# Four conditioned transformer blocks on one core: the modulation moved behind the turn, as a scale and a shift per channel

## The chip, the cores and the metric

One core of one Trainium2 chip runs the whole program. The metric is the device time of one execution in microseconds (us). Five engines work side by side, each through its own list in order: TensorE (PE in the rows, PEld for its weight loads), VectorE (DVE), ScalarE (ACT), GpSimd (POOL) and SyncE (SP), which issues the DMAs. They meet at semaphores.

## What is computed

Two items (B = 2) of 512 tokens with 144 channels go through three conditioned transformer layers and a rotation. The part that matters:

```python
mod = silu(c) @ w_adaln + b_adaln            # per item, 6 vectors of 144
sh_msa, sc_msa, g_msa, sh_mlp, sc_mlp, g_mlp = split(mod, 6)
h = _ln(x) * (1 + sc_msa) + sh_msa           # layer norm, then scale and shift per channel
qkv = h @ w_qkv + b_qkv
attn = softmax(q @ k.T * hd ** -0.5)         # 16 heads of 9
x = x + g_msa * ((attn @ v) @ w_proj + b_proj)
xn = _ln(x) * (1 + sc_mlp) + sh_mlp
x = x + g_mlp * mlp(xn)                      # layer 0: 4 experts, top 2; layers 1, 2: one MLP
...
x = x + ((x @ U) @ (R - 1)) @ U.T            # U: QR of P, R: matrix exponential of a skew matrix
```

## The kernel before

Tokens lie on partitions, four tiles of 128 per item (T = 4). A block is one layer of one item, six in all; each takes 64 steps (16 heads times four key tiles), and a step is one score matrix on PE (`s_bank`, L1383), its exponential on ACT (L786), and one score matrix for the row maximum of the next group of heads (`m_bank`, L1400; the maximum on DVE, L959). Every four steps follows a product with the values into `o_bank` (L1422): four matmuls side by side, each with 32 columns of weights.

All other work is woven into the steps. `stages(block)` lists it: `norm`, `qkv`, `proj`, `gate`, `mlp`, `mods` (the modulation vectors), `rotate`, `prep` (splitting weights on POOL). Each stage consists of slots; `BANKS_OF` says how many of the two `d_bank`s each slot takes and `ROOM` how many steps it gets. PE does a slot at the end of its step, the other engines at the start of their next. HEAD (the first norm and qkv) and TAIL (everything behind the last attention) are not woven into anything. A QR and a matrix exponential run beside it as the solver (`elim`, `lu` and others).

Every linear layer takes its tokens turned, channels on partitions, as four operands in reduced precision: `h_hi` and `h_lo` (channels 0 to 127 and what is lost in rounding them) and `h_d`, 96 rows that hold the last 16 channels three times, with a row of ones for the bias. A `norm` stage makes them, in three slots. It has four kinds: `msa` and `mlp` (layer norm with modulation, 12 in all), `o` (the attention result, 6) and `x` (the last x, 2). In slot 0 DVE takes the statistics (L999 to L936), scales the four tiles (L1018), and POOL multiplies and adds the modulation (`mod`, a row of channels copied over all partitions; L700, L701) and lays the last channels out (L704); for `o` POOL copies the attention result (L703). In slots 1 and 2 PE turns two tiles each, two transposes a tile (L1454, L1455), then ACT takes `h_hi` and `h_d` out of the banks (L798, L799) and DVE the remainders (L1027, L1030).

What sets the order: the lists above, and for SP `load_order()`, which sorts the loads by a step. An `item` load (weights for a `prep`) has the step `FIRST_SLOT` of an earlier `prep`, which is that of the next stage that has a slot. POOL is held by its own list alone, so it runs ahead of the steps until data is missing.

## Time and profile before

| | us |
|---|---|
| median of 2 runs | 917.59 (917.23 to 917.95) |
| the profiled execution: its own time | 917.12 |
| its span, first instruction to last | 915.1 |
| PE busy (share of the span) | 733.2 (80%) |
| DVE busy | 568.6 (62%) |
| ACT busy | 384.8 (42%) |
| POOL busy | 182.6 (20%) |

The span and what lies around it (2.0 us) make the execution's own time. Busy shares are means over the whole span; which engine the others wait for changes every few microseconds. Matmuls overlap in the pipeline, so their busy time is not the time that each adds; the distance from one start to the next is.

### The profile page before, as it was taken

The page shows a single profiled execution, that of the slowest core. Times are in us where ns is not written, and L with a number is a line of the kernel's source. Part 1 is how long each engine was busy: PE and PEld are TensorE (multiplying, and loading weights), DVE is VectorE, ACT ScalarE, POOL GpSimd, SP SyncE. Part 2 cuts the span into 40 slices and gives each one's busy share as a digit, 9 for nine tenths or more (in the row PEclk, how much of TensorE's full clock was granted, in tenths as well). Part 3 has the DMA queues.
Part 4 walks back from the last instruction along what each step waited for, and adds up shares of the span by engine and source line. Part 5 has one row for each costly group of instructions (what it writes and reads, how often), then busy time and mean ns, then how long its engine had stood idle before and what let it go on. Part 6 is the DMA issues. An engine that isn't in the chain of part 4 may idle for free.

```text
span 915.1 us, 11156 instructions
## 1 busy us (share of the span) xinstructions
PE 733.2 (80%) x3571; PEld 426.7 (47%) x3571; DVE 568.6 (62%) x1656; ACT 384.8 (42%) x690; POOL 182.6 (20%) x389
## 2 busy tenths in 40 slices
PE   6597889967987799688868876878886789979746
PEld 1353344434764445466445443545443455446325
DVE  3368786885218578832575687477787567784342
ACT  0221465434442555254245342436343356646511
POOL 6412012440132300231323003021003110030020
PEclk9955999988998799789887897979897889999957
DMA  3210100110111000012100000100000101000000
GB/s 88 70 35 6 32 14 17 44 31 13 44 38 55 1 24 12 13 33 66 47 4 17 9 12 12 33 1 12 13 12 12 33 1 25 17 7 1 13 1 13
DMA packets 22714, 21.23 MB, mean 23 GB/s; under 512 B 4831, under 2 KB 17015, under 8 KB 22658
## 3 DMA queue, kind: packets, MB, share of 16 engines
q1 hardware_dynamic: 22610, 20.52, 8.5%
q8 instruction: 29, 0.48, 0.2%
q14 instruction: 27, 0.22, 0.1%
q10 hardware_dynamic: 48, 0.02, 0.0%
HBM read 13.62 MB, written 0.61 MB: 16 GB/s over the span
## 4 chain that ended last, share of the span: by engine, by line
PE 55%; DVE 31%; issue 5%; POOL 4%; ACT 3%; SPq 1%; DMA 1%; DVEq 0%; POOLq 0%; ACTq 0%
DVE row_max L959 10%; PE m_bank L1400 9%; PE o_bank L1422 8%; PE d_bank L1537 7%; PE s_bank L1383 6%; PE d_bank L1483 3%; PE m_bank L1589 3%; PE m_bank L1409 2%; PE d_bank L1528 2%; DVE h_tok L1018 2%; PE d_bank L1530 1%; PE d_bank L1529 1%; PE d_bank L1454 1%; PE d_bank L1531 1%; PE d_bank L1440 1%
## 5 line engine op out<-in xcount | busy, mean ns | idle before, releaser
L786 ACT ACTIVATE probs<-s_bank 128x512 f32<-128x512 f32 x384 | 223.2, 598 | 380.5 <-PE s_bank L1383 378.4
L959 DVE TENSOR_REDUCE row_max<-m_bank 128x1 fp32r<-128x512 f32 x384 | 255.5, 686 | 124.3 <-PE m_bank L1400 117.9
L1400 PE MATMUL m_bank<-k_pad,q_t 128*128 128x512 f32 x348 | 170.7, 504 | 43.0 <-DVE row_max L959 13.1
L1383 PE MATMUL s_bank<-q_t,k_pad 128*128 128x512 f32 x384 | 168.9, 443 | 2.8 <-ACT probs L786 1.9
L1400 PEld LDWEIGHTS m_bank<-k_pad,q_t 128*128 128x128 f32 x348 | 70.3, 207 | 117.1 <-issue 38.5
L1422 PE MATMUL o_bank<-probs,v_aug 128*32 128x512 f32 x768 | 113.6, 666 | 1.3 <-ACT probs L786 0.7
L1383 PEld LDWEIGHTS s_bank<-q_t,k_pad 128*128 128x128 f32 x384 | 79.3, 207 | 23.9 <-ACT probs L786 12.1
L1537 PE MATMUL d_bank<-w,g_act 128*128 128x144 f32 (+1 forms) x480 | 61.8, 288 | 8.7 <-issue 8.7
L1537 PEld LDWEIGHTS d_bank<-w,g_act 128*128 128x128 f32 (+1 forms) x480 | 59.5, 190 | 14.4 <-ACT g_act L865 13.1
L700 POOL TENSOR_TENSOR h_tok<-h_tok,mod 128x144 f32<-128x144 f32 x48 | 24.0, 499 | 209.1 <-DVE h_tok L1018 209.1
L1589 PE MATMUL m_bank<-gram_rows,ident 64*64 64x208 f32 (+42 forms) x128 | 40.3, 403 | 16.8 <-DVE gram_rows L1190 16.2
L865 ACT ACTIVATE g_act<-d_bank 128x512 f32<-128x512 f32 (+1 forms) x60 | 35.3, 596 | 27.1 <-PE d_bank L1531 27.1
L1454 PE MATMUL d_bank<-ident,h_tok 128*128 128x128 f32 x80 | 26.8, 349 | 19.5 <-POOL h_tok L704 19.4
L1409 PE MATMUL m_bank<-ident_r,row_max 128*128 128x128 f32 x96 | 18.7, 326 | 28.9 <-issue 8.0
L703 POOL COPY h_tok<-o_tok 128x144 f32<-128x144 f32 x24 | 7.3, 306 | 165.9 <-DVE o_tok L977 165.9
L1528 PE MATMUL d_bank<-h_hi,ff_hi 128*128 128x512 f32 (+1 forms) x60 | 27.1, 451 | 16.6 <-ACT g_act L865 7.2
L1409 PEld LDWEIGHTS m_bank<-ident_r,row_max 128*128 128x128 f32 x96 | 15.4, 228 | 51.7 <-issue 30.5
L1218 DVE TENSOR_SCALAR s_sign<-m_bank 64x1 f32<-64x1 f32 x64 | 9.3, 146 | 43.9 <-PE m_bank L1589 43.3
L728 POOL TENSOR_TENSOR qs_tok<-qkv_tok,qs_tok 128x144 fp32r<-128x144 f32 x24 | 11.4, 476 | 122.1 <-ACT ks_tok L836 121.7
L1589 PEld LDWEIGHTS m_bank<-gram_rows,ident 64*64 64x64 f32 x128 | 14.2, 156 | 42.5 <-DVE gram_rows L1190 24.5
L966 DVE SCALAR_TENSOR_TENSOR q_t<-m_bank,q_t 128x512 fp32r<-128x512 f32 x24 | 16.6, 691 | 27.3 <-PE m_bank L1409 27.2
L1422 PEld LDWEIGHTS o_bank<-probs,v_aug 128*32 128x32 f32 x768 | 15.6, 111 | 35.7 <-issue 29.0
(244 smaller groups left out, 1152.9 us busy)
## 6 DMA issues: line engine op xcount, KB each, us to landing
k_pad<-k_t SPq DMA_DIRECT2D x96, 64.0 KB, 2.0
raw_a<-in_L_cond_w_dram SPq DMA_DIRECT2D x10, 288.0 KB
w<-in_L_cond_w_dram SPq DMA_DIRECT2D x10, 288.0 KB
w_rows<-in_L_cond_W_dram SPq DMA_DIRECT2D x8, 141.8 KB
raw_d<-in_L_cond_w_dram SPq DMA_DIRECT2D x30, 36.0 KB
x_tok<-in_x_dram SPq DMA_DIRECT2D x2, 288.0 KB, 4.2
w<-in_L_cond_W_fc_dram SPq DMA_DIRECT2D x2, 288.0 KB
raw_a<-in_L_cond_W_fc_dram SPq DMA_DIRECT2D x2, 288.0 KB
```

What stands on the lines that cost most here:

```text
L786: act.activation(probs[:, n % PROBS, :], s_banks[n % S_BANKS][:, :], ACT.Exp, scale=HD ** -0.5)\
L865: act.activation(g_act[rows, f, :], bk[rows, :], ACT.Gelu_apprx_tanh).then_inc(drained, 1)
L959: dve.tensor_reduce(row_max[:, grp % 2, t, MAXROW + 32 * j:MAXROW + 32 * j + 1], bk[:, :], AX.X, ALU.max).then_inc(drained, 1)
L1383: pe.matmul(s_banks[n % S_BANKS][:, :], k_pad[:, grp % PADS, j, kt * P:(kt + 1) * P], q_t[:, par, g, :], start=True, stop=True).then_inc(s ...
L1400: ins = pe.matmul(bk[:, :], q_t[:, par, g, t * P:(t + 1) * P], k_pad[:, grp % PADS, j, :], start=True, stop=True)
L1409: ins = pe.matmul(bk[:, t * P:(t + 1) * P], row_max[:, grp % 2, t, :], ident_r[:, :], start=True, stop=True)
L1422: ins = pe.matmul(o_bank[32 * j:32 * j + 32, :], v_aug[:, par, kt, at:at + 32], probs[:, (GRP * quad + j) % PROBS, :], start=(kt == 0), st ...
L1454: pe.transpose(a_bank[:, cols], h_tok[:, t, 0:P], ident[:, :])
L1483: ins = pe.matmul(bk[:, g * P:(g + 1) * P], src[:, (slot - 3) % 2, g * GRP:(g + 1) * GRP, :] .rearrange("p h w -> p (h w)"), ident_r[:, :] ...
L1528: pe.matmul(bk[0:n, :], ff_hi[:, i, c], h_hi[:, :], start=True, stop=False)
L1537: return pe.matmul(bk[:, t % 2 * C:(t % 2 + 1) * C], g_act[0:k, f, t * P:(t + 1) * P], w2[0:k, i, f, :], start=(f == 0), stop=(f == FT))
L1589: ins = pe.matmul(bk[0:S, j:j + src.shape[1]], ident[0:S, j:j + 1].to_broadcast([S, S]), src, start=True, stop=True)
```

## The change

- `mod` as rows is gone. `mods(l)` now makes shift and scale of both items as columns (a channel per partition) with 32 matmuls of two columns each; `gates(l)` makes the two gate vectors as rows, for both items, in a stage of its own.
- DVE stops at the statistics and one small product (`mean_by`). ACT scales the tokens (L824), in slot 1.
- PE turns all four tiles in slot 2. The 16 last channels are no longer laid out three times by POOL: three matmuls with 32 columns of weights write the three places of the bank.
- Scale and shift are applied as the turned tokens leave the bank: ACT makes `h_hi`, `h_d` and a full `h_full`, DVE makes `h_part` and `h_lo`, POOL the middle rows of `h_d`.
- `o` and `x` become a stage `lay` of one slot, in which PE turns the attention result and the last x where they lie.

```diff
 def stages(block):
     if block == 0:
-        out += [("norm", 1, "msa"), ("qkv", 1), ("prep", 1), ("prep", 2), ("mods", 1, 0), ("prep", 3)]
+        out += [("norm", 1, "msa"), ("qkv", 1), ("gates", 0), ("prep", 1), ("prep", 2), ("prep", 3)]
...
-HEAD = [("mods", 0, 0), ("mods", 0, 1), ("prep", 0), ("norm", 0, "msa"), ("qkv", 0)]
+HEAD = [("mods", 0), ("prep", 0), ("norm", 0, "msa"), ("qkv", 0)]
...
-BANKS_OF = {"prep": (), "mods": (2,), "norm": (0, 2, 0), "qkv": (2, 2, 0, 2, 2, 2, 2), "proj": (2,), "gate": (1, 0),
+BANKS_OF = {"prep": (), "mods": (1,), "gates": (2,), "norm": (0, 0, 2), "lay": (2,), "qkv": (2, 2, 0, 2, 2, 2, 2), "proj": (2,), "gate": (1, 0),
...
 # SyncE: load_order()
-    todo += [(LAST_SLOT[("mods", 1, 1)], ("ada", 2))]
+    todo += [(LAST_SLOT[("gates", l - 1)], ("ada", l)) for l in range(1, LAYERS)]
...
 # GpSimd: norm (its four multiplies, adds and copies per tile are gone)
+                pool.wait_ge(s["h_part_ready"], seen.next("modulated"))
+                pool.wait_ge(s["h_d_ready"], seen.next("norm"))
+                pool.tensor_tensor(h_d[32:64, :], h_part[32:64, :], h_d[32:64, :].bitcast(F32), ALU.subtract)\
+                    .then_inc(d_free, 1)
...
 # ScalarE: norm, slot 1 and slot 2
+                for t in range(T):
+                    act.activation(h_tok[:, t, 0:C], x_tile(b, t), ACT.Identity, scale=rstd[:, t:t + 1],
+                                   bias=mean_by[:, t:t + 1]).then_inc(s["h_tok_ready"], 1)
                 yield
+                act.wait_ge(s["h_turned"], T * seen.next("norm"))
+                act.activation(h_hi[:, :], a_bank[:, :], ACT.Identity, scale=scale, bias=shift)\
+                    .then_inc(s["h_hi_ready"], 1)
+                act.wait_ge(s["h_part_ready"], seen.n["modulated"])
+                act.activation(h_d[:, :], d_bank[0:DW, :], ACT.Identity, scale=mod_d[:, l % 2, v + 1, b:b + 1],
+                               bias=mod_d[:, l % 2, v, b:b + 1]).then_inc(s["h_d_ready"], 1)
+                act.activation(h_full[:, :], a_bank[:, :], ACT.Identity, scale=scale, bias=shift)\
+                    .then_inc(s["h_lo_full"], 1)
...
 # VectorE: norm, slot 0 (end) and slot 2
-                            ins = dve.tensor_scalar(h_tok[:, t, 0:C], tile, mean_var[:, t, 0:1], rstd[:, t:t + 1],
-                                                    ALU.subtract, ALU.mult)
+                dve.scalar_tensor_tensor(out=mean_by[:, :], in0=mean_var[:, :, 0], scalar=-1.0, in1=rstd[:, :],
+                                         op0=ALU.mult, op1=ALU.mult).then_inc(s["stats_ready"], 1)
...
+                dve.wait_ge(s["h_turned"], T * seen.n["norm"])
+                dve.tensor_scalar(h_part[32:64, :], d_bank[32:64, :], mod_d[32:64, l % 2, v + 1, b:b + 1],
+                                  mod_d[32:64, l % 2, v, b:b + 1], ALU.mult, ALU.add)\
+                    .then_inc(s["h_part_ready"], 1)
+                dve.wait_ge(s["h_hi_ready"], seen.n["norm"])
+                dve.wait_ge(s["h_lo_full"], seen.next("modulated"))
+                dve.tensor_tensor(h_lo[:, :], h_full[:, :], h_hi[:, :].bitcast(F32), ALU.subtract)\
+                    .then_inc(a_free, 1)
...
 # TensorE: mods, and the turn of norm and lay
+                for i, v in enumerate((0, 1, 3, 4)):
+                    for ada, c, first in ((ada_a, c_wide_a, True), (ada_d, c_wide_d, False)):
+                        pe.matmul(bk[:, B * i:B * (i + 1)], ada[:, v * C:v * C + P], c[:, :, 0], start=first,
+                                  stop=not first)
+                    for ada, c, first in ((ada_a, c_wide_a, True), (ada_d, c_wide_d, False)):
+                        for r in range(0, DW, 32):
+                            ins = pe.matmul(bk[r:r + 32, B * (4 + i):B * (5 + i)], ada[:, v * C + P:v * C + P + 32],
+                                            c[:, :, 0], start=first, stop=not first, skip_group_check=True)
...
-                    pe.transpose(a_bank[:, cols], h_tok[:, t, 0:P], ident[:, :])
-                    pe.transpose(d_bank[0:DW, cols], h_tok[:, t, P:P + DW], ident[:, :]).then_inc(s["h_turned"], 1)
+                    pe.transpose(a_bank[:, cols], tile[:, 0:P], ident[:, :])
+                    for r in range(0, DW, 32):
+                        ins = pe.matmul(d_bank[r:r + 32, cols], tile[:, P:P + 32], ident[:, :], start=True, stop=True,
+                                        skip_group_check=True)
+                    ins.then_inc(s["h_turned"], 1)
```

How the order moves, at the three places that matter. PE, the turn of the `mlp` norm of block 0 (woven into block 1). Before:

```order
L1383 MATMUL s_bank<-q_t,k_pad 128x512 [waits probs_ready]
L1454 MATMUL d_bank<-ident,h_tok 128x128 [waits h_tok_ready,d_drained1,d_drained0]
L1455 MATMUL d_bank<-ident,h_tok 96x128
L1454 MATMUL d_bank<-ident,h_tok 128x128 [waits h_tok_ready]
L1455 MATMUL d_bank<-ident,h_tok 96x128
L1400 MATMUL m_bank<-k_pad,q_t 128x512 [waits m_drained2,pad_in0]
```

And now:

```order
L1455 MATMUL s_bank<-q_t,k_pad 128x512 [waits probs_ready]
L1543 MATMUL d_bank<-ident,h_tok 128x128 [waits h_tok_ready,d_drained0,d_drained1]
L1545 MATMUL d_bank<-ident,h_tok 32x128 x3
L1543 MATMUL d_bank<-ident,h_tok 128x128 [waits h_tok_ready]
L1545 MATMUL d_bank<-ident,h_tok 32x128 x3
```

Four tiles now stand in one row where two did, and between the transposes stand matmuls 32 columns wide.

PE, the turn of the attention result of block 0, at the step in which the last group's result is turned (L1430 before, L1502 now). Before, the score matrices of two more steps stand between the two:

```order
L1430 MATMUL o_bank<-ident,o_t 128x128 x3
L1400 MATMUL m_bank<-k_pad,q_t 128x512 [waits m_drained0]
L1383 MATMUL s_bank<-q_t,k_pad 128x512 [waits probs_ready]
L1400 MATMUL m_bank<-k_pad,q_t 128x512 [waits m_drained1]
L1383 MATMUL s_bank<-q_t,k_pad 128x512 [waits probs_ready]
```

And now:

```order
L1502 MATMUL o_bank<-ident,o_t 128x128 x3
L1543 MATMUL d_bank<-ident,o_tok 128x128 [waits o_taken,d_drained0,d_drained1]
L1545 MATMUL d_bank<-ident,o_tok 32x128 x3
L1543 MATMUL d_bank<-ident,o_tok 128x128
L1545 MATMUL d_bank<-ident,o_tok 32x128 x3
```

PE now waits for DVE's division (`o_taken`) directly behind the turn that the division needs.

SP, the loads of the weights for `prep` 2 (`raw_a` and `raw_d` of `w`, item 2) and 3 (`w_qkv`, `w_proj`, item 3). Before, they stand ahead of 39 small loads of the skew matrix's rows:

```order
L576 DMA skew<-v_scratch 1x2x40
L514 DMA k_pad<-k_t 32x512 x8
L500 DMA raw_a<-in_L_cond_w_dram 128x576
L500 DMA raw_d<-in_L_cond_w_dram 16x576 x3
L500 DMA raw_d<-in_L_cond_b_dram 1x576 x2
L500 DMA raw_a<-in_L_cond_w_qkv_dram 128x432
```

And now behind all of them:

```order
L596 DMA skew<-v_scratch 1x2x2
L596 DMA skew<-v_scratch 1x2x1
L521 DMA raw_a<-in_L_cond_w_dram 128x576
L521 DMA raw_d<-in_L_cond_w_dram 16x576 x3
L521 DMA raw_d<-in_L_cond_b_dram 1x576 x2
L521 DMA raw_a<-in_L_cond_w_qkv_dram 128x432
```

The sort step of items 2 and 3 went from 50 to 70, because the `prep`s now stand behind the last slot of their block. On POOL, `prep` 2 and 3 still stand ahead of the `mlp` norm of block 0.

## Rows read from the trace of the kernel before

**Rows 1.** The page's chain that ended last, by engine.

```profile
PE 55%; DVE 31%; issue 5%; POOL 4%; ACT 3%; SPq 1%; DMA 1%; DVEq 0%; POOLq 0%; ACTq 0%
```

**Rows 2.** The chain of waits at one woven norm: start, duration (us), work.

```profile
202.08 1.62 DVE h_tok L1018 x4
...
204.89 0.77 PE m_bank L1589 x2
```

**Rows 3.** Groups: busy us, mean ns of one | idle before, and what ended it.

```profile
L1018 DVE TENSOR_SCALAR h_tok<-x_tok,mean_var,rstd 128x144 f32<-128x144 f32 x48 | 19.5, 468 | 0.4
...
L1027 DVE TENSOR_TENSOR h_lo<-d_bank,h_hi 128x512 fp32r<-128x512 f32 x20 | 13.7, 685 | 22.9 <-ACT h_hi L798 22.9
...
L798 ACT ACTIVATE h_hi<-d_bank 128x512 fp32r<-128x512 f32 x20 | 11.9, 596 | 32.8 <-PE d_bank L1455 32.8
...
L977 DVE TENSOR_TENSOR o_tok<-o_bank,o_rden 128x144 f32<-128x144 f32 x24 | 7.4, 308 | 0.8
```

**Rows 4.** Timeline of PE around one product with the values: start, duration.

```profile
161.49 0.40 PE L1383 MATMUL s_bank<-q_t,k_pad 128*128 128x512 f32 x1
161.81 1.06 PE L1422 MATMUL o_bank<-probs,v_aug 128*32 128x512 f32 x8
162.81 0.50 PE L1589 MATMUL m_bank<-gram_rows,ident 64*64 64x172 f32 x2
...
163.58 0.40 PE L1383 MATMUL s_bank<-q_t,k_pad 128*128 128x512 f32 x1
163.81 0.39 PE L1400 MATMUL m_bank<-k_pad,q_t 128*128 128x512 f32 x1
```

**Rows 5.** The chain of waits behind that norm.

```profile
206.38 1.87 PE o_bank L1422 x8
...
209.83 0.21 PE d_bank L1454
...
211.60 0.11 PE d_bank L1454
```

**Rows 6.** Timeline of PE at the gate of block 0.

```profile
217.49 0.27 PE L1364 MATMUL d_bank<-lay_hi,h_hi 128*128 128x4 f32 x1
217.62 0.25 PE L1365 MATMUL d_bank<-lay_hi,h_lo 128*128 128x4 f32 x1
```

**Rows 7.** Timeline of HEAD.

```profile
8.72 1.78 PE L1439 MATMUL d_bank<-ada_a,c_wide_a 128*128 128x432 f32 x2 [8.72 <-DVE c_wide_d L953]
...
23.49 0.94 DVE L999 BATCH_NORM_STATS2 stat<-x_tok 128x6 f32<-128x144 f32 x4
...
27.06 1.65 DVE L1018 TENSOR_SCALAR h_tok<-x_tok,mean_var,rstd 128x144 f32<-128x144 f32 x4
...
33.05 0.42 PE L1455 MATMUL d_bank<-ident,h_tok 128*96 128x128 f32 x1
```

**Rows 8.** Timeline of SP's queue.

```profile
160.66 0.58 SPq L500 DMA_DIRECT2D raw_a<-in_L_cond_w_dram  x1
...
175.26 18.63 SPq L576 DMA_DIRECT2D skew<-v_scratch  x32
...
196.43 4.12 SPq L576 DMA_DIRECT2D skew<-v_scratch  x7
```

**Rows 9.** Timeline of POOL: the end of `prep` 3.

```profile
187.02 1.40 POOL L679 TENSOR_TENSOR lay_d<-raw_d,lay_d 32x576 fp32r<-32x576 f32 x1
```

**Rows 10.** Stretches: length, busy us (instructions) of PE, PEld, DVE, ACT, POOL, granted clock, DMA share, GB/s.

```profile
200.00:211.00 11.00, 6.11 (x22) 3.30 (x23) 6.51 (x23) 1.19 (x2) 4.64 (x12) 0.54 0.13 37
...
731.00:736.00 5.00, 4.71 (x16) 3.67 (x16) 3.66 (x10) 1.79 (x3) 2.44 (x7) 0.50 0.00 0
...
468.00:478.00 10.00, 8.89 (x52) 6.06 (x52) 6.98 (x20) 6.22 (x13) 0.00 (x0) 1.00 0.00 0
```

**Rows 11.** Timeline of PE: first starts behind two idle times (in brackets).

```profile
468.21 0.27 PE L1615 MATMUL m_bank<-rot,skew_b 64*64 64x64 f32 x1 [2.67 <-DVE lu L1226]
...
731.29 0.35 PE L1589 MATMUL m_bank<-lu,ident 64*64 64x6 f32 x2 [3.22 <-DVE lu L1226]
```

More of the change, by code:

```diff
@@ L93, in stages @@
     if block == 1:
[L94 removed]
+        out += [("mods", 1)]
     if block == 2:
[L96 removed]
+        out += [("gates", 1), ("prep", LAYER_ITEM[2])]
     if block == 3:
[L98 removed]
+        out += [("mods", 2)]
     if 1 <= block < BLOCKS - 1:
         out += [("norm", block + 1, "msa"), ("qkv", block + 1)]
+    if block == BLOCKS - 2:
+        out += [("gates", 2)]
     if block == BLOCKS - 1:
[L102 removed]
+        out += [("lay", block - 1, "x"), ("rotate", 0)]
     return out
 def after_attention(block):
[L107 removed]
+    out = [("lay", block, "o"), ("proj", block), ("norm", block, "mlp")]
     if block // B == 0:
@@ L749, in solver @@
                     pool.partition_all_reduce(rs_norm[:, 1, :], rs_norm[:, 0, :], S, RMAX).then_inc(s["norm_out"], 1)
-            walk = {"norm": norm, "qkv": qkv, "mlp": mlp}
+            walk = {"norm": norm, "lay": lay, "qkv": qkv, "mlp": mlp}
             def side(todo):
@@ L879, in solver @@
                     act.activation(gram_rows[:, :], bk[0:S, 0:S + C], ACT.Copy).then_inc(drained, 1)
-            walk = {"norm": norm, "qkv": qkv, "gate": gate, "mlp": mlp}
+            walk = {"mods": mods, "norm": norm, "lay": lay, "qkv": qkv, "gate": gate, "mlp": mlp}
             def side(todo):
@@ new lines, in norm @@
+                b, l = blk % B, blk // B
+                v = 0 if kind == "msa" else 2
+                if kind == "msa" and blk < B:
+                    dve.wait_ge(x_in[b], 16)
+                for i in range(T):
+                    dve.bn_stats(stat[:, i, :], x_tile(b, i)).then_inc(s["dve_done"], 1)
+                done[0] += T
+                fill[0]()
+                dve.wait_ge(s["dve_done"], done[0])
+                for i in range(T):
+                    dve.bn_aggr(mean_var[:, i, :], stat[:, i, :]).then_inc(s["dve_done"], 1)
@@ L1292, in solver @@
                                             m_d[64:DW, b, :].bitcast(F32), ALU.subtract))
-            walk = {"mods": mods, "norm": norm, "qkv": qkv, "proj": proj, "gate": gate, "mlp": mlp,
-                    "rotate": rotate}
+            walk = {"mods": mods, "gates": gates, "norm": norm, "lay": lay, "qkv": qkv, "proj": proj, "gate": gate,
+                    "mlp": mlp, "rotate": rotate}
             def side(todo):
@@ L1441, in mods, with gates @@
+            def gates(l):
+                for b in range(B):
+                    bk, _ = take(ring)
+                    cols = lambda ada: ada[:, :].rearrange("p (v c) -> p v c", c=C)[:, 2:6:3, :]
+                    to = bk[:, 0:2 * C].rearrange("p (v c) -> p v c", v=2)
+                    pe.matmul(to, c_wide_a[:, b, :], cols(ada_a), start=True, stop=False)
+                    pe.matmul(to, c_wide_d[:, b, :], cols(ada_d), start=False, stop=True)\
                         .then_inc(s["mods_full"], 1)
@@ L1459, in norm, with lay @@
+            def norm(blk, kind):
+                if not h_ready:
+                    pe.wait_ge(s["ident_ready"], 1)
+                yield
+                yield
+                turn_tokens(blk, kind)
+                yield
+            def lay(blk, kind):
+                turn_tokens(blk, kind)
                 yield
@@ L1641, in solver @@
                 last[chain] = ready
-            walk = {"mods": mods, "norm": norm, "qkv": qkv, "proj": proj, "gate": gate, "mlp": mlp,
-                    "rotate": rotate}
+            walk = {"mods": mods, "gates": gates, "norm": norm, "lay": lay, "qkv": qkv, "proj": proj, "gate": gate,
+                    "mlp": mlp, "rotate": rotate}
             def side(todo):
```

236 lines of the change are left out of this document (129 added, 107 removed).

## The prediction

> **What bounds the kernel now.** I read the chain of waits first. Its shares by engine [rows 1] say that no engine bounds the whole: 55% of the span hangs on PE and 31% on DVE, in turns. Inside attention a step is a handover between the score matrices on PE and the row maximum on DVE; POOL and ACT hold 4% and 3%, so the multiplies and copies that the change takes from POOL are worth almost nothing by itself. What counts is where the woven stages make one of the two wait.
>
> Next, the same chain around one norm [rows 2]. DVE scales four tiles from 202.08 to 203.70, then does what stands behind them in its list, and PE starts again at 204.89. In all ten woven norms the four L1018 stand on the chain, and PE idles 3.2 us (the shortest, [rows 11]) to 6.0 us (here) in a row. Behind the norm PE is the later engine again and its starts follow one another on the chain [rows 5]. So: ahead of the turn DVE sets the time, at the turn and behind it PE does.
>
> The clock comes with this. In the stretch that holds this norm PE is busy 6.11 of 11.00 us and the granted clock is 0.54, so most of it runs at the lower level, 1.2 GHz [rows 10]; the next stretch runs at 2.4 GHz. The same transpose is 0.21 us from its successor at the lower level and 0.11 at the upper [rows 5].
>
> The sums below are against the profiled execution, 917.1 us (span 915.1 and 2.0 around it), 0.5 under the median of the two runs.
>
> **(a) DVE ahead of the turn.** Gone: four scalings, 1.62 us a norm [rows 2] (0.468 each by itself [rows 3]; they overlap). New: one product over 128x4, which I take at 0.2. Net -1.4, all of it on the chain, in ten woven norms: **-14**.
>
> **(b) The turn on PE.** Before, a tile is two transposes, 0.22 us at the upper level (0.42 at the lower) [rows 5]. Now it is one transpose, then three matmuls with 32 columns of weights. These are plain f32 products, which the trace shows as two records each (the two records of one product in [rows 7]). The nearest row is the product with the values [rows 4], which is also 32 columns wide and side by side. Its eight records take 1.00 us from the first start (161.81) to the next engine-wide matmul (162.81). It streams 512 columns and the new one 128, so what streams shrinks to a quarter. Two sets of four records that streamed at the pace of the 128-wide matmuls, 512 columns in 0.23 (163.58 to 163.81), would take 0.46. What is left, 0.54, is either slower streaming, which shrinks too, or a price for changing the shape, which does not. I split it: 0.36 for 128 columns, between 0.22 (nothing but streaming) and 0.6. Going in costs 0.09 more: the score matrix ahead of the product is 0.32 from it (161.49 to 161.81), against 0.23 ahead of a matmul of its own shape [rows 4]. New tile: 0.11 + 0.09 + 0.36 = 0.56, that is +0.34 at the upper level. At the lower, the same product took 1.87 [rows 5], and the same working gives 0.89, +0.47. A mean of 0.40 by four tiles is +1.6 a turn. Sixteen turns are woven (ten norms, six `lay`), so 26; part of it fills time in which PE would have waited for DVE, and I take 85%: **+22**, bounds +6 (0.11 more a tile, the change of shape free) and +30.
>
> **(c) Behind the turn.** Before, ACT takes `h_hi` (0.596) and then `h_d`, while DVE makes `h_lo` (0.685) [rows 3]. Now ACT makes `h_hi`, `h_d` and `h_full` in a row, and only then may DVE subtract: 2.5 to 2.8 us against 2.0, +0.6 to +0.8 in ten norms, while PE has score matrices to do. POOL's new subtraction over 32x512, which I scale from the 1.40 of 32x576 [rows 9] to some 1.3, ends at about the same time. I take half: **+4** (0 to +8). Behind it in ACT's list stand the exponentials, and PE waits for those. No row of before has an activation with a scale and a shift per channel. The Trainium skill ("ScalarE: Activation LUTs", on the price of an ACTIVATE) says that each pointer operand of 128x1 adds about 93 ns; by that, seven activations with two such operands each would add about 1.3 us a norm, and an estimate of the total by the page is about 943 if half of it shows; no run here shows it yet.
>
> **(d) Scaling on ACT.** Four small activations stand directly ahead of the turn, a step earlier in most norms than PE needs them. I take +0.3 in ten: **+3** (0 to +6).
>
> **(e) `lay` for the attention result.** PE turns it in the step of the last group, so it waits for DVE's reciprocal and product (0.31 [rows 3], 0.25 for the first by the same scale, and the handover): 0.7 by five, **+3.5**. Before, POOL's copies and two steps lay between.
>
> **(f) Modulation vectors, woven.** Before, two layers in 16 products of 432 columns, each 1.78 us at the lower level [rows 7] and half of that at the upper: 14 us. Now six gate rows of 288 columns, 1.2 each (7.1), and twice 32 products with two columns, 64 records. The nearest rows are the gate's matmuls of four columns, 0.13 apart [rows 6]: at most 8 plus the changes of shape, and 3.5 if three narrow ones run side by side; I take 5.5. Together 18: +4 on PE, -1 on DVE: **+3** (-1 to +8). The Trainium skill ("TensorEngine Tiling (Array Packing)", Instruction Overhead) puts the floor of a small matmul at about 60 cycles, which is far under the 0.13 of the row; an estimate by the page makes this term 8 us smaller, 929 in all.
>
> **(g) Weights for `prep` 2 and 3.** Their loads now stand behind the skew loads, which hold SP's queue for 18.6 and 4.1 us [rows 8]; item 2 was issued at 160.66, and I put it at about 179. POOL needs 27.8 us from that issue to the end of `prep` 3 (187.02 + 1.40 [rows 9]). It would be free at 207, and only then does the new step of the `mlp` norm of block 0 on POOL (the middle rows of `h_d`) come: it ends at 208, where PE wants it near 201.5. PE then waits at the gate. **+6.5**, from 0 (the queue is quicker than that) to +12.
>
> **(h) HEAD.** Nothing covers it. The vectors took from 8.72 to 22.65 (16 records by 0.87 [rows 7]); now 64 records at the lower level, 4.5 to 14, taken as 8.8: -5. From the scaling (27.06) to the end of the turn (33.47) POOL's rows paced it [rows 7]: 6.4, and now 4.4: -2. Behind the turn +0.7. **-6** (-2 to -10).
>
> **(i) TAIL.** DVE's scaling goes, POOL's copies go, the turns grow: **-1.5**.
>
> Sum: -14 + 22 + 4 + 3 + 3.5 + 3 + 6.5 - 6 - 1.5 = +20.5, so **937 us**. A measurement of this kernel tells about 2% from no change: 899 to 936. The forecast lies on that edge.
>
> **Rivals.** *The turn is cheap* (25%). The narrow matmuls start a few ns apart and the price in (b) is only streaming; then (b) is +6, and (f) loses 3: about 918, and 910 to 926 with the spread of the rest. For it speaks that the records in [rows 4] overlap almost wholly; against it the 1.00 us that the two sets take all the same.
>
> *The clock stays up* (12%): the other side, not slower. Behind the stall of 6.0 us and behind the one of 3.22 PE runs at the lower level (0.54 and 0.50), behind the one of 2.67 at the upper (1.00) [rows 2, 10, 11]. With 1.4 less ahead of the turn, five of the ten stalls (3.9, 3.4, 4.0, 3.2 and 3.5) come out at 2.6 and less. Behind each stood some 6 us of PE work at the lower level, so each gives back about 3, -15 in all: 922 on top of my own sum, 903 if the turn is cheap as well, 912 between the two. It decides if the five stretches vanish and the waits behind the turn (c) stay short; these are the ones that speak against it, since they grow by what (c) adds and may bring a stretch of their own.
>
> *The loads cost more* (15%). If SP's queue puts item 2 behind later loads too, or `prep` 3 waits longer, PE stalls at the gate by 12 and more, with a stretch at the lower level behind it, and (c) and (d) come out at their upper ends: 945 to 955.
>
> My own case has 48%.
>
> **How the numbers follow.** The range takes the four cases in: 910 leaves out the low end of the second rival, 953 the last of the third. Faster than 899 needs the clock and a cheap turn at once and more: 0.09. Slower than 936: the third rival and somewhat more than half of my own case, 0.45. Within 2%: 0.46.
>
> **What would show each step.** (a) PE idles 1 to 1.5 us less ahead of each norm. (b) A tile of the turn takes 0.5 to 0.6 us from one transpose to the next; 0.35 and less is the first rival. (c) DVE's `h_lo` starts 2 us and more after the last turned tile. (e) An idle time of 0.5 to 1 us ahead of the `lay` transposes. (g) Item 2 is issued at about 179 and PE waits at the gate of block 0 for POOL; if POOL is there first, the term is nothing. (h) HEAD's first statistics start near 18.4 instead of 23.49. The clock rival shows as fewer stretches near 0.5. I am wrong in sign if (b) stays near its lower bound, since all that is left on the other side is (c) to (g).

## The result and the profile after

The changed kernel took 984.45 us, the median of 11 executions (973.27 to 988.55), beside 932.28 us for the kernel before on the same chips (10 executions, 917.23 to 944.00). The ratio is 1.070, 95% interval 1.0644 to 1.0755; executions of either kernel fall into a faster and a slower group, and the ratio compares the means of the faster groups, 983.1 and 918.7 us. The forecast was 937 with a range to 953: the sign was right, and the slowdown about three times as large against the execution that the sum was made against (979.4 against 917.1 us, +62.3). Executions of one program lie up to 38 us apart (912.58 to 950.39 for the kernel before, over all rounds), and the kernel before was profiled at the lower end, so each variant below is read by its ratio first and by its trace second.

The head of the page of the changed kernel: the span, then busy time, share and instructions of each engine; and below it the chain of waits by engine, as in [rows 1].

```profile
span 977.6 us, 12149 instructions
...
PE 794.4 (81%) x4139; PEld 458.0 (47%) x4139; DVE 551.1 (56%) x1606; ACT 418.2 (43%) x750; POOL 131.1 (13%) x206
...
PE 61%; DVE 27%; ACT 5%; issue 5%; POOL 0%; DVEq 0%; ACTq 0%; POOLq 0%
```

PE was busy 733.2 of 915.1 us before and 794.4 of 977.6 now. Its idle time is therefore 181.9 before and 183.2 now: nearly all of the +62.5 is busy time of PE. I divided that time by what it was spent on, each matmul counted from its start to the next start or its own end: the turns went from 27.9 to 54.8 us (+26.9), the modulation from 28.3 to 23.3 (-5.0), and **everything else, the same matmuls in the same number, from 676.9 to 716.3 (+39.4)**. One group of the page, of the kernel before and of the changed one, shows the last item: the product with the values, busy us and mean ns of one.

```profile
L1422 PE MATMUL o_bank<-probs,v_aug 128*32 128x512 f32 x768 | 113.6, 666 | 1.3 <-ACT probs L786 0.7
```

```profile
L1494 PE MATMUL o_bank<-probs,v_aug 128*32 128x512 f32 x768 | 125.6, 732 | 8.4 <-DVE o_tok L1025 7.0
```

These are the same 768 records, 10% longer. The clock does that. Behind 100 us the clock record of the trace has 19 stretches at the lower level before, 177 us in all, and 30 now, 248 us. (The expectations below count from the first record on: 225 and 299 us.) Within these stretches the matmuls that the change does not touch were at work for 109.5 us before and for 189.5 now, 80 us more. At the lower level they take nearly twice as long (0.36 us from one 432-column matmul to the next, 0.20 at the upper), so by that estimate 36 to 40 us of the 80 are the clock's, which is close to the whole +39. The stretch around the `mlp` norm of block 0, answering to [rows 10] (the same columns):

```profile
199.00:203.00 4.00, 1.77 (x6) 0.78 (x6) 3.59 (x11) 1.00 (x3) 3.15 (x11) 1.00 0.00 0
203.00:227.00 24.00, 20.95 (x81) 12.59 (x81) 11.69 (x36) 8.85 (x16) 5.92 (x6) 0.50 0.11 28
```

Before, the lower level held from 200.8 to 211.1, and PE worked for 6.2 of these 10.3 us. Now it holds 24 us, and PE works for 21 of them.

The turn itself, first in HEAD at the lower level, then in the `msa` norm of item 0's second layer at the upper (timeline of PE, answering to [rows 5] and [rows 7]):

```profile
20.80 0.48 PE L1543 MATMUL d_bank<-ident,h_tok 128*128 128x128 f32 x1
21.21 0.65 PE L1545 MATMUL d_bank<-ident,h_tok 128*32 128x128 f32 x6
21.79 0.48 PE L1543 MATMUL d_bank<-ident,h_tok 128*128 128x128 f32 x1
...
300.01 0.33 PE L1543 MATMUL d_bank<-ident,h_tok 128*128 128x128 f32 x1
300.27 0.42 PE L1545 MATMUL d_bank<-ident,h_tok 128*32 128x128 f32 x6
300.62 0.33 PE L1543 MATMUL d_bank<-ident,h_tok 128*128 128x128 f32 x1
```

A tile is 0.99 us at the lower level and 0.61 at the upper, where it was 0.42 and 0.22.

Behind that last turn stands what the prediction priced too low. The timeline of all engines:

```profile
301.96 0.78 ACT L832 ACTIVATE h_hi<-d_bank,mod_a 128x512 fp32r<-128x512 f32 x1 [1.71 <-PE d_bank L1545]
...
302.85 0.69 DVE L1006 TENSOR_REDUCE row_max<-m_bank 128x1 fp32r<-128x512 f32 x1 [2.70 <-PE m_bank L1472]
303.57 0.80 DVE L1082 TENSOR_SCALAR h_part<-d_bank,mod_d 32x512 f32<-32x512 f32 x1
304.41 0.77 ACT L835 ACTIVATE h_d<-d_bank,mod_d 96x512 fp32r<-96x512 f32 x1 [1.67 <-DVE h_part L1082]
305.09 0.76 ACT L837 ACTIVATE h_full<-d_bank,mod_a 128x512 f32<-128x512 f32 x1
305.35 1.26 POOL L715 TENSOR_TENSOR h_d<-h_part,h_d 32x512 fp32r<-32x512 f32 x1 [32.03 <-ACT h_d L835]
...
305.95 1.21 DVE L1087 TENSOR_TENSOR h_lo<-h_full,h_hi 128x512 fp32r<-128x512 f32 x1 [1.58 <-ACT h_full L837]
...
308.06 1.22 PE L1472 MATMUL m_bank<-k_pad,q_t 128*128 128x512 f32 x2 [4.84 <-DVE gram_rows L1262]
...
309.50 0.56 PE L1436 MATMUL d_bank<-lay_hi,h_hi 128*128 128x432 f32 x1
309.86 0.56 PE L1437 MATMUL d_bank<-lay_hi,h_lo 128*128 128x432 f32 x1
```

Read it from above: DVE does a row maximum first, so `h_part` is late; ACT waits for `h_part` (1.67 us idle) before `h_d`; `h_full` comes behind `h_d`; DVE waits for `h_full` (1.58). Behind DVE's wait stand the row maxima and the solver's step, and PE waits 4.84 us for those. Then it goes on at the lower level (0.36 us from L1436 to L1437).

### The profile page after: what moved, and what is told of

Read it like the earlier page. It is cut to its first block, busy times and chain, and to the rows that moved or that the text cites. A ratio compares the mean times of both kernels' runs of the same rounds, so it can differ in the third digit from the quotient of the medians.

```text
span 977.6 us, 12149 instructions
## 1 busy us (share of the span) xinstructions
PE 794.4 (81%) x4139; PEld 458.0 (47%) x4139; DVE 551.1 (56%) x1606; ACT 418.2 (43%) x750; POOL 131.1 (13%) x206
## 4 chain that ended last, share of the span: by engine, by line
PE 61%; DVE 27%; ACT 5%; issue 5%; POOL 0%; DVEq 0%; ACTq 0%; POOLq 0%
PE m_bank L1472 10%; DVE row_max L1006 10%; PE o_bank L1494 10%; PE s_bank L1455 7%; PE d_bank L1638 6%; PE m_bank L1690 3%; PE d_bank L1545 3%; PE d_bank L1584 3%; PE d_bank L1543 2%; PE m_bank L1481 2%; PE d_bank L1629 2%; DVE gram_rows L1262 1%; PE d_bank L1436 1%; DVE h_lo L1087 1%; PE d_bank L1632 1%
## 5 line engine op out<-in xcount | busy, mean ns | idle before, releaser
L1472 PE MATMUL m_bank<-k_pad,q_t 128*128 128x512 f32 x348 | 177.2, 521 | 53.7 <-DVE lu L1298 20.6
L1455 PE MATMUL s_bank<-q_t,k_pad 128*128 128x512 f32 x384 | 174.3, 458 | 5.0 <-ACT probs L800 4.2
L1494 PE MATMUL o_bank<-probs,v_aug 128*32 128x512 f32 x768 | 125.6, 732 | 8.4 <-DVE o_tok L1025 7.0
L1455 PEld LDWEIGHTS s_bank<-q_t,k_pad 128*128 128x128 f32 x384 | 82.1, 215 | 27.6 <-ACT probs L800 15.8
L715 POOL TENSOR_TENSOR h_d<-h_part,h_d 32x512 fp32r<-32x512 f32 x12 | 15.1, 1256 | 521.9 <-ACT h_d L835 521.9
L1013 DVE SCALAR_TENSOR_TENSOR q_t<-m_bank,q_t 128x512 fp32r<-128x512 f32 x24 | 16.6, 691 | 44.4 <-PE m_bank L1481 44.4
L1436 PE MATMUL d_bank<-lay_hi,h_hi 128*128 128x432 f32 (+2 forms) x56 | 22.5, 402 | 16.6 <-DVE h_lo L1087 9.9
L1254 DVE RECIPROCAL s_small<-m_bank 64x1 f32<-64x1 f32 x64 | 10.0, 156 | 45.4 <-PE m_bank L1690 44.7
L1690 PEld LDWEIGHTS m_bank<-lu,ident 64*64 64x64 f32 x128 | 13.3, 145 | 41.9 <-issue 18.6
L1690 PE MATMUL m_bank<-lu,ident 64*64 64x64 f32 (+42 forms) x128 | 20.5, 241 | 15.2 <-DVE lu L1298 8.5
```

What stands on the lines that cost most here:

```text
L1436: pe.matmul(dst, h1, w_hi, start=True, stop=False)
L1455: pe.matmul(s_banks[n % S_BANKS][:, :], k_pad[:, grp % PADS, j, kt * P:(kt + 1) * P], q_t[:, par, g, :], start=True, stop=True).then_inc(s ...
L1472: ins = pe.matmul(bk[:, :], q_t[:, par, g, t * P:(t + 1) * P], k_pad[:, grp % PADS, j, :], start=True, stop=True)
L1494: ins = pe.matmul(o_bank[32 * j:32 * j + 32, :], v_aug[:, par, kt, at:at + 32], probs[:, (GRP * quad + j) % PROBS, :], start=(kt == 0), st ...
L1690: ins = pe.matmul(bk[0:S, j:j + src.shape[1]], ident[0:S, j:j + 1].to_broadcast([S, S]), src, start=True, stop=True)
```

## The experiments

Two theories at first. N: the narrow turn costs the time, by its length and by the clock behind it. W: the waits behind the turn do. A third, K, came out of the first four runs: whatever is changed, most of the time passes through the clock level. Three experiments further down (the useless work, the scaling given to POOL, and the three parts together) have their ratio against about 926 us, the mean of all thirteen executions of the kernel before in their round, where 1.070 is against 918.7; there the times are compared.

**One part alone, the narrow turn, on the kernel before.**

```diff
-                    pe.transpose(d_bank[0:DW, cols], h_tok[:, t, P:P + DW], ident[:, :]).then_inc(s["h_turned"], 1)
+                    for r in range(0, DW, 32):
+                        ins = pe.matmul(d_bank[r:r + 32, cols], h_tok[:, t, P + r:P + r + 32], ident[:, :], start=True,
+                                        stop=True, skip_group_check=True)
+                    ins.then_inc(s["h_turned"], 1)
```

> The kernel before with one part of the change alone: in every turn the 96-wide transpose of the last channels becomes three f32 products with 32 columns of weights; DVE, ACT and POOL do what they did. Theory N (the narrow turn costs the time, by its own length and by the TensorE clock, which falls behind it): 80 tiles by about 0.39 us is 31 us on PE, the time at the lower clock level grows by 40 us and more from 225, and the whole is 35 to 50 us slower, ratio 1.04 to 1.055. Theory W (the waits behind the turn cost it): the turn alone fills time in which PE would wait, the time at the lower level stays within 20 us of 225, and the whole is 10 to 28 us slower, ratio 1.01 to 1.03.

Measured: ratio 1.0574 (1.0511 to 1.0636), where the whole change has 1.070. In its trace (983 us) the turns take 33 us more, PE idles 12 us less, and the other matmuls take 44 us more, with 292 us at the lower level. That is a little above N's range, and more than its length gives. The trace is of one of the two longer of four executions, and the ratio rests on the other two (966.97 and 972.83), so the 44 and 292 us stand at the upper end.

**One part alone, the longer chain behind the turn.**

```diff
                 act.activation(h_d[:, :], d_bank[0:DW, :], ACT.Copy).then_inc(s["h_hi_ready"], 1)
+                if kind in ("msa", "mlp"):
+                    act.activation(h_full[:, :], a_bank[:, :], ACT.Copy).then_inc(s["h_lo_full"], 1)
...
+                if kind in ("msa", "mlp"):
+                    dve.wait_ge(s["h_lo_full"], seen.next("modulated"))
-                dve.tensor_tensor(h_lo[:, :], a_bank[:, :], h_hi[:, :].bitcast(F32), ALU.subtract)\
+                dve.tensor_tensor(h_lo[:, :], h_full[:, :] if kind in ("msa", "mlp") else a_bank[:, :],
+                                  h_hi[:, :].bitcast(F32), ALU.subtract)\
```

> The kernel before with the longer chain behind the turn alone: in msa and mlp norms ACT makes a third copy of the bank (h_full) behind h_hi and h_d, and DVE's h_lo waits for it. Theory W: DVE stands some 1.3 us longer behind the turn in each of ten woven norms, and what it holds up (row maxima, then PE) comes 1.3 to 2 us later: 13 to 25 us slower, ratio 1.014 to 1.03. Theory N: PE has score matrices to do in this time, so 0 to 6 us, ratio 1.00 to 1.007.

Measured: 1.0243 (1.0217 to 1.0268), W's number, but not W's way. PE's idle time is the same (+0.3 us against the trace of before); the other matmuls take 21.5 us more, with 224 us at the lower level instead of 177. Its four executions (938.21 to 941.45) lie where three of the eight of the kernel before lie in the same round (938.89 to 943.69), so how much of the 2.4% is its own is less sure than the interval says.

**Undoing parts of the change.** In the changed kernel, `h_full` ahead of `h_d`:

```diff
-                act.wait_ge(s["h_part_ready"], seen.n["modulated"])
-                act.activation(h_d[:, :], d_bank[0:DW, :], ACT.Identity, scale=mod_d[:, l % 2, v + 1, b:b + 1],
-                               bias=mod_d[:, l % 2, v, b:b + 1]).then_inc(s["h_d_ready"], 1)
                 act.activation(h_full[:, :], a_bank[:, :], ACT.Identity, scale=scale, bias=shift)\
                     .then_inc(s["h_lo_full"], 1)
+                act.wait_ge(s["h_part_ready"], seen.n["modulated"])
+                act.activation(h_d[:, :], d_bank[0:DW, :], ACT.Identity, scale=mod_d[:, l % 2, v + 1, b:b + 1],
+                               bias=mod_d[:, l % 2, v, b:b + 1]).then_inc(s["h_d_ready"], 1)
```

> The changed kernel with two activations swapped: ACT makes h_full ahead of h_d, so that h_lo on DVE need not wait for h_part and h_d. Theory W: h_lo ends 1 to 1.5 us earlier in ten norms and the idle time of PE behind the turn (3.3 to 5.0 us each) shrinks by as much: 10 to 18 us faster than the changed kernel, ratio to before 1.05 to 1.06 instead of 1.07. Theory N: nothing, 1.07.

Measured: 1.066 (1.0628 to 1.0692), not told apart from 1.070. PE's idle time did fall by 14 us against the changed kernel, as W asked; the other matmuls took 11 us more, with 283 us at the lower level. What the waits gave, the clock took.

The wide turn back in twelve of twenty turns:

```diff
+                    d2 = h_tok[:, t, P + 32:P + DW].rearrange("p (r w) -> p r w", r=2)[:, :, 0:CR]
+                    pool.tensor_copy(d2, h_tok[:, t, P:C].unsqueeze(1).to_broadcast([P, 2, CR]))\
+                        .then_inc(s["laid"], 1)
...
+                    if kind in ("msa", "mlp"):
+                        pe.transpose(d_bank[0:DW, cols], tile[:, P:P + DW], ident[:, :]).then_inc(s["h_turned"], 1)
+                        continue
```

> The changed kernel with the old turn in the twelve msa and mlp norms: POOL lays the 16 last channels out two more times behind ACT's scaling (one small copy a tile), and PE does one 96-wide transpose instead of three narrow products; the turns of the attention result and of the last x stay narrow. Theory N: 48 tiles by 0.39 us and more is 19 to 22 us less on PE, the time at the lower clock level falls from 299 towards 240, and the whole is 30 to 45 us faster than the changed kernel, ratio to before 1.02 to 1.04. Theory W: the waits behind the turn stay, so 8 to 19 us faster, ratio 1.05 to 1.06, and the time at the lower level falls by less than 20 us.

Measured: 1.0635 (1.0603 to 1.0668), not clearly under 1.070. The turns fell by 18 us as expected, PE idled 8 us more (POOL's copies now stand between ACT and the turn, and PE waits 16.8 us for them at four turns), and 273 us passed at the lower level. N is too simple as well: taking the narrow turn away does not give back what adding it costs.

**The clock directly: useless work in PE's idle times.** In the kernel before:

```diff
+AGAIN = {FIRST_SLOT[st] + 2: 12 for st in WOVEN if st[0] == "norm" and st[2] in ("msa", "mlp")}
...
-                pe.matmul(s_banks[n % S_BANKS][:, :], k_pad[:, grp % PADS, j, kt * P:(kt + 1) * P], q_t[:, par, g, :],
-                          start=True, stop=True).then_inc(s["scores_full"], 1)
+                for _ in range(1 + AGAIN.get(n, 0)):
+                    ins = pe.matmul(s_banks[n % S_BANKS][:, :], k_pad[:, grp % PADS, j, kt * P:(kt + 1) * P],
+                                    q_t[:, par, g, :], start=True, stop=True)
+                ins.then_inc(s["scores_full"], 1)
```

> The kernel before with useless work for PE: in ten steps, one in each woven msa or mlp norm, two steps behind the start of DVE's statistics, the score matrix of that step is computed 13 times instead of once (the same result, 12 matmuls of 0.23 to 0.43 us, some 2.8 us, where PE stands idle for 3.2 to 6.0 us). Theory K (the clock level carries most of the time that every variant so far gained or lost; an idle time of PE puts it down, and work of any use keeps it up): the time at the lower level falls by 40 us or more, and the kernel is 8 to 20 us faster, ratio 0.98 to 0.99. Rival (idle time as such): the added work is hidden where PE waits and adds up to 1 us a step where the exponential comes late: 0 to 10 us slower, ratio 1.00 to 1.01.

Measured: 1.0047 (0.9997 to 1.0096), the rival's number: the added matmuls are hidden, and nothing is won. K's forecast fails here; the trace, of the longest of ten executions (941.28), has 210 us at the lower level. And in the changed kernel, the same with

```diff
+AGAIN = {FIRST_SLOT[st] + 2: 8 for st in WOVEN if st[0] == "norm"}
+AGAIN.update({LAST_SLOT[st] + 1: 10 for st in WOVEN if st[0] == "norm"})
```

> The changed kernel with the same useless work in its idle times: 8 more score matmuls two steps behind the start of the statistics, and 10 more in the step behind the turn, in each of ten norms (some 1.8 and 2.3 us). Theory K: the lower level's time falls from 299 by 50 us or more, 15 to 30 us faster than the changed kernel, ratio to before 1.035 to 1.055. Rival: 0 to 15 us slower, ratio 1.07 to 1.085.

Measured: 969.8 us, the mean of four executions (961.73 to 974.63), beside 983.1 of the changed kernel. (The ratio is 1.0473, 1.038 to 1.0567, against 926 us; against 919.3, this round's counterpart of the 918.7 behind 1.070, it is 1.055.) With 180 matmuls more the kernel is 13 us or 1.4% faster, a little less than K asked, and 204 us pass at the lower level instead of 248. In the two traces the score matrices take 43.5 us more, PE idles 34 less, and all other matmuls outside the turns and the vectors take 17 less (577 to 560). The timeline of PE at the norm shown above:

```profile
298.06 0.73 PE L1476 MATMUL m_bank<-k_pad,q_t 128*128 128x512 f32 x2
298.63 2.67 PE L1458 MATMUL s_bank<-q_t,k_pad 128*128 128x512 f32 x11
303.87 0.74 PE L1476 MATMUL m_bank<-k_pad,q_t 128*128 128x512 f32 x2 [2.57 <-DVE gram_rows L1264]
304.45 0.40 PE L1458 MATMUL s_bank<-q_t,k_pad 128*128 128x512 f32 x1
304.69 0.36 PE L1438 MATMUL d_bank<-lay_hi,h_hi 128*128 128x432 f32 x1
304.89 0.36 PE L1439 MATMUL d_bank<-lay_hi,h_lo 128*128 128x432 f32 x1
```

The idle time is 2.57 instead of 4.84, and the linear layer behind it runs at the upper level: 0.20 us from one matmul to the next, where the changed kernel has 0.36. This is the experiment that shows the clock as a cause, and not only as a companion: work was added and none taken away, and the untouched matmuls got shorter. It shows it for a part: 13 us net of 64 (983.1 less 918.7), from four executions; in the kernel before, the same step won nothing.

**Term (a) alone: DVE's scaling given to POOL, on the kernel before.**

```diff
-                            ins = dve.tensor_scalar(h_tok[:, t, 0:C], tile, mean_var[:, t, 0:1], rstd[:, t:t + 1],
-                                                    ALU.subtract, ALU.mult)
...
+                        link(pool.tensor_scalar(tile, x_tok[:, b * T + t, :], mean_var[:, t, 0:1], rstd[:, t:t + 1],
+                                                ALU.subtract, ALU.mult))
```

> The kernel before with term (a) alone: DVE no longer scales the tiles in msa and mlp norms; POOL does it (one more operation a tile, about 0.5 us, ahead of its two), the turn stays as it was. If the prediction's -14 for DVE's time ahead of the turn holds: 10 to 16 us faster, more where a stretch at the lower clock level goes, ratio 0.975 to 0.99; POOL ends about 2 us later in each norm, and if PE waits for that at the turn, the gain goes and the ratio is 1.00 to 1.015.

Measured: 1.0218 (1.0149 to 1.0287), slower (946.2 us on the mean, where the kernel before has 926). The idle time of PE ahead of the norm of block 0 fell from 5.96 to 3.99 us. But POOL's new operation takes 0.85 us a tile, not 0.5, and PE waits for POOL at the last tile:

```profile
202.41 0.87 POOL L704 TENSOR_SCALAR h_tok<-x_tok,mean_var,rstd 128x144 f32<-128x144 f32 x1 [11.61 <-DVE rstd L942]
...
203.10 0.77 PE L1601 MATMUL m_bank<-gram_rows,ident 64*64 64x161 f32 x2 [3.99 <-DVE gram_rows L1202]
...
211.49 0.33 PE L1466 MATMUL d_bank<-ident,h_tok 128*128 128x128 f32 x1 [1.80 <-POOL h_tok L710]
```

So it does not isolate (a): of the 5.96 us, 1.80 came back at the last tile (3.99 + 1.80 = 5.79).

**Three parts mended together** (the wide turn in the norms, `h_lo` on POOL, `lay` with an empty slot ahead), and the second and third of these alone:

```diff
 # h_lo on POOL (shortened)
-                dve.tensor_tensor(h_lo[:, :], h_full[:, :], h_hi[:, :].bitcast(F32), ALU.subtract)\
+                pool.tensor_tensor(h_lo[:, :], h_full[:, :], h_hi[:, :].bitcast(F32), ALU.subtract)\
                     .then_inc(a_free, 1)
 # lay later: this entry of BANKS_OF (and "lay": (2, 2) in ROOM)
-"lay": (2,)
+"lay": (0, 2)
```

> The changed kernel with three parts mended together: the wide turn in msa and mlp norms (POOL lays the last channels out), h_lo on POOL instead of DVE (so DVE waits for nothing behind the turn but the bank), and the turn of the attention result two steps later. If these three are what the change costs: ratio to before 0.99 to 1.02. If each is replaced by another wait (POOL now has 2.5 us behind the turn before PE may go on) or the clock falls all the same: 1.04 to 1.06.

> The changed kernel with one empty slot ahead of each lay, so that PE turns the attention result some two steps behind the last group's turn and does not wait for DVE's division (0.85 to 1.4 us in the changed kernel's trace) and less behind it. If the place of the turn is a main cost: 5 to 15 us faster than the changed kernel, ratio to before 1.05 to 1.065. If not: 1.065 to 1.075.

> The changed kernel with h_lo subtracted by POOL instead of DVE, so that DVE waits for nothing of ACT behind the turn. Theory W: PE's idle times of 3.3 to 5.0 us behind ten turns go or shrink by 2 us and more (if POOL's 2.5 us behind ACT do not take their place at the next linear layer), 10 to 25 us faster than the changed kernel, ratio 1.04 to 1.06. If the waits are replaced by POOL's: 1.065 to 1.075.

Measured: 969.2 us on the mean together (1.0472, 1.0363 to 1.0582, against 926 us), 974.6 for the later `lay` (1.0576, 1.0526 to 1.0626) and 988.6 for `h_lo` on POOL (1.0708, 1.0655 to 1.0761), beside 983.1 of the changed kernel. The place of `lay` is a cost of about 1%, and the three together give back 14 of the 64 us. POOL's subtraction replaces one wait by another, as the rival said; the page's group of the first matmul of a linear layer, with the idle time before it and what ended it:

```profile
L1438 PE MATMUL d_bank<-lay_hi,h_hi 128*128 128x432 f32 (+2 forms) x56 | 22.4, 399 | 30.1 <-POOL h_d L720 23.4
```

In the changed kernel that idle time is 16.6 us.

**Work moved without a change in it.** The kernel before with another room for one slot:

```diff
-ROOM = {"prep": (), "mods": (1,), "norm": (4, 1, 2),
+ROOM = {"prep": (), "mods": (1,), "norm": (4, 2, 2),
```

> The kernel before with no change in its work: the table of room gives the middle slot of a norm 2 steps instead of 1, so the woven slots of a block stand a step or so elsewhere. Theory K (what every variant of the kernel before lost, some 20 us, is mostly where PE's idle times fall and so how long the clock stays at its lower level): 8 to 25 us slower, ratio 1.01 to 1.027, with 30 to 80 us more at the lower level behind the first step (177 before) and no more work on any engine. Rival (each variant lost by its own added work): within 5 us, ratio 0.995 to 1.005.

Measured: 1.0024 (0.9981 to 1.0067) over 12 executions. So K is wrong where it says that any variant loses 20 us; work that only moved cost nothing here. Its profiled execution, 939.6 us, one of its longest, still shows what the clock alone does: the same matmuls, PE idle 12 us less, the other matmuls 31 us more, and 256 us at the lower level.

**HEAD's part.** Two, then three of four halves of the first layer's modulation out of HEAD:

```diff
-HEAD = [("mods", 0, 0), ("mods", 0, 1), ("prep", 0), ("norm", 0, "msa"), ("qkv", 0)]
+HEAD = [("mods", 0, 0), ("prep", 0), ("norm", 0, "msa"), ("qkv", 0)]
...
```

> The kernel before with the modulation of the second item taken out of HEAD and woven into block 0. HEAD's gain in the changed kernel is 8.3 us up to the first step; here four of the eight products go from HEAD, 7 us at the lower level, and come back in block 0 at 3.5 us. Theory of the sum (HEAD is bare, so its part is a gain by itself): 3 to 8 us faster, ratio 0.991 to 0.997. Theory K: HEAD's gain shows up to the first step, and the end moves by up to 20 us either way with the time at the lower level.

> The kernel before with three of the four halves of the first layer's modulation taken out of HEAD and woven into block 0 (the half that the first norm needs stays). If HEAD's bare time is a gain by itself: 3 us beyond the variant that moved two halves, 6 to 12 us faster than before, ratio 0.987 to 0.994. If block 0 gives it back: 0.995 to 1.00.

Measured: 0.9949 (0.9908 to 0.999) and 1.0022 (0.9978 to 1.0066). The first beats both kernels by a little; that the second, which moves more, does not, says that this gain is no larger than what the clock gives or takes.

**Length or shape of the turn.** The kernel before with a longer turn of the old shape, and with the narrow one only in the `o` and `x` kinds:

```diff
+                    for _ in range(3):
+                        pe.transpose(a_bank[:, cols], h_tok[:, t, 0:P], ident[:, :])
+                    for _ in range(2):
+                        ins = pe.transpose(d_bank[0:DW, cols], h_tok[:, t, P:P + DW], ident[:, :])
```

> The kernel before with a longer turn that is not narrow: each tile's 128-wide transpose is done three times and the 96-wide one twice, with the same result, 0.55 us a tile at the upper clock level and 1.05 at the lower, beside 0.61 and 0.98 of the narrow turn. Theory L (the narrow turn costs what it does by its length alone): as the kernel before with the narrow turn, 35 to 55 us slower, ratio 1.04 to 1.06. Theory S (its shape, 32 columns of weights in f32, brings the clock down beside its length): 12 to 30 us slower, ratio 1.013 to 1.032, with less time at the lower level behind the first step than the 292 us of the narrow variant's trace.

> The kernel before with the narrow turn in the o and x kinds alone (8 of 20 turns, which stand in stretches where PE waits for nothing), the msa and mlp norms keep the 96-wide transpose. Theory L: 32 tiles by 0.39 us, 8 to 20 us slower, ratio 1.01 to 1.02. Theory S: a stretch at the lower level behind most of these turns as well, 20 us and more, ratio above 1.02.

Measured: 1.0496 (1.0431 to 1.0561) for the long turn, beside 1.0574 (1.0511 to 1.0636) for the narrow one, which rests on two executions. Length alone gives most of it. In its trace (950 us) the turns take 28.5 us more, the rest 10 more, PE idles 6 less, and 194 us pass at the lower level, against 292 of the narrow one. That points to the shape for what the narrow turn costs beyond its length, but the intervals of the two ratios overlap, and the traces stand further apart (950 and 983 us) than the ratios, so it isn't shown. The `o` and `x` turns alone took 945.6 us, a median between 927.8 and 954.9, beside 933.8: too scattered for a verdict.

## Why the prediction was wrong

- **The step that failed: every term of the sum kept the clock levels of the trace of before.** Term (b) took a mean of the two levels, and the level entered otherwise only in the rivals: as a chance to gain in the second, as one stretch at the gate in the third. It went the other way: 71 us more at the lower level, +39 us on matmuls that the change does not touch. The rest of the +62 is near the sum in size (turns +26.9, vectors -5.0, idle time +1.3), though not in every term. The second rival's condition was met only in part: the longest idle times ahead of the first nine woven norms fell from 42.2 us in all to 26.0, but only two of the nine came under the 2.67 us of [rows 11], and the waits behind the turn grew, as the rival's own sentence against it had it; behind the one shown above PE ran at the lower level.
- **(c), behind the turn: wrong in size by far.** It stood at +4, since PE was thought to have score matrices to do. In eight of the ten woven norms PE now idles 3.3 to 5.0 us in a row there (4.84 above); the longest idle times within 9 us behind the ten turns make 36 us, where they made 13 to 16 before. The chain has two links that the prediction didn't have: ACT waits for DVE's `h_part`, which stands behind a row maximum, and the activations and `h_lo` are slower than their rows of before (`h_hi` 0.78 us for 0.596, `h_lo` 1.21 for 0.685).
- **(a), ahead of the turn:** -14 in ten norms; 16 us less idle time in nine. The size was right, and the waits behind the turns, (c) and (e), took it back: PE's idle time is 1.3 us longer in all. Of (d), +3 forecast, little showed: PE waited 0.3 us in the ten woven norms for ACT's scaled tiles.
- **(b), the turn:** 0.56 and 0.89 us a tile forecast, 0.61 and 0.99 measured; +22 forecast for the sixteen woven turns, +22.4 of PE's time measured there (+26.9 with HEAD and TAIL). The first rival, a cheap turn, fell. The three narrow products took 0.35 us at the upper level (300.27 to 300.62 above), where 0.36 was taken between 0.22 and 0.6. The closeness of the total is in part luck: a tile cost more than forecast, but some fourteen of the sixteen turns stood at the upper level, and the sum took the mean of both.
- **(e), `lay`:** 0.7 by five forecast; the lines of `o_tok` give 6.3 us in six (one in TAIL), and behind three of the six PE waits another 2 us for `h_d`. The experiment with a later `lay` puts the whole at 1%.
- **(f), the vectors:** 18 us forecast on PE in the woven steps, 17.5 measured.
- **(g), the weights: the loads came as late as forecast, and cost nothing.** Item 2 was issued at 181.66 (179 forecast) and `prep` 3 ended at 207.9 (207), but POOL then waited for ACT, not PE for POOL. The timelines of SP and POOL, answering to [rows 8] and [rows 9]:

```profile
181.66 0.40 SPq L521 DMA_DIRECT2D raw_a<-in_L_cond_w_dram  x1
...
206.49 1.40 POOL L704 TENSOR_TENSOR lay_d<-raw_d,lay_d 32x576 fp32r<-32x576 f32 x1
210.46 1.26 POOL L715 TENSOR_TENSOR h_d<-h_part,h_d 32x512 fp32r<-32x512 f32 x1 [2.58 <-ACT h_d L835]
```

- **(h), HEAD:** -6 forecast, -8.3 measured up to the first exponential (76.67 before, below now); the vectors took 5.8 us instead of 8.8. (i), TAIL: -1.5 forecast, -0.2 measured behind the last exponential (50.0 and 49.8 us).

```profile
68.33 0.60 ACT L800 ACTIVATE probs<-s_bank 128x512 f32<-128x512 f32 x1 [20.89 <-PE s_bank L1455]
```

The Trainium skill ("ScalarE: Activation LUTs", What ACT_TABLE_LOAD costs) was weighed at (c): about 93 ns for each pointer operand. The trace agrees: `h_hi` over 128x512 takes 0.78 us with a scale and a shift per channel and 0.596 [rows 3] without, 2 by 0.09. The Trainium skill ("TensorEngine Tiling (Array Packing)", Instruction Overhead) was weighed at (f): about 60 cycles for each matmul. At the lower level 60 cycles are 0.05 us by an estimate from that page. The trace of HEAD differs from it: the 16 records with 128 columns of weights take 0.26 us each and the 48 narrow ones, three side by side, 0.035 each, so here the time went with the width of the weights.

What stays open: why the clock falls more often behind the narrow turn than behind a wide one of nearly equal length, if it does, and why taking parts back returns so little. On the kernel before the narrow turn alone cost 53 us and the longer chain 22; in the changed kernel the wide turn in twelve of twenty gave back 7, `h_full` first 5, and the three parts together 14. The runs show that most of the slowdown passes through the time at the lower level, not what sets that time in each case.

## What to carry to other kernels

- Look at the clock as a term of the sum wherever PE has idle times of some microseconds: an edit that moves or lengthens them can change the price of matmuls that it does not touch, and here that was the largest term (+39 of 62 us).
- An operation taken from ahead of a handover and put behind it is not off the path: ask, at the new place, which engine waits in order, and what of others stands behind it in its list.

## What the runs showed of the hardware

- The clock fell with PE at work throughout, by the profile. At the vectors of the third layer in the changed kernel (32 products of two columns), PE is busy 3.00 of 3.00 us and then 7.00 of 7.00, and the granted clock goes from 1.00 to 0.52 in their midst:

```profile
623.00:626.00 3.00, 3.00 (x47) 2.82 (x45) 2.76 (x10) 0.87 (x2) 0.00 (x0) 1.00 0.27 93
626.00:633.00 7.00, 7.00 (x50) 3.95 (x47) 5.58 (x27) 1.19 (x2) 0.00 (x0) 0.52 0.00 0
```

- DVE's subtraction of two operands in SBUF took 1.204 us (the median of 12) while POOL subtracted at the same time, and 0.692 in the variant in which `h_full` comes first and POOL starts later. The line of `h_lo` in the changed kernel, then in that variant (least, median, most in ns):

```profile
L1087 DVE TENSOR_TENSOR h_lo<-h_full,h_hi x12: 831/1204/1212, 26.3 to 950.6; 128x512 fp32r<-128x512 f32 x12
```

```profile
L1087 DVE TENSOR_TENSOR h_lo<-h_full,h_hi x12: 691/692/694, 25.4 to 947.0; 128x512 fp32r<-128x512 f32 x12
```

The Trainium skill ("SBUF — State Buffer", SBUF: two separate sides) says that VectorE and GpSimd share a pair of ports, which one of the two holds for a whole instruction when VectorE reads two operands from SBUF while GpSimd reads there too. The 0.5 us agree with that: at the norm shown above POOL's subtraction ran on for 0.66 us (305.95 to 306.61) after DVE's had begun.
